# A macaron block on eight cores: another order in its front, and a softplus sum on GpSimd

## What was changed

The sums for the thresholds are accumulated in PSUM by two matmuls, in place of one matmul of two columns and a reduction by DVE. The first ternary block is made in two halves. The fourth hidden block is put ahead of the sum for the projection weights. The statistics of the third half (`stats(2)`) stand ahead of the last remainder. The rows of the mixer's first half are transposed into two banks by feature halves, with a copy for each, and the products of the first half wait for each copy by itself. One tap of the first block is put ahead of `normed(3)`. In the softplus, ACT makes the exponential ahead of the positive part, GpSimd adds the two, and DVE has one operation less. The second store is split into two, one issued by ACT.

```diff
@@ sync
-            for h in range(2):
-                sp.wait_ge(s_x, TILES + (h + 1) * HT)
-                sp.dma_start(out[:, h * HT * DM:(h + 1) * HT * DM], flat(x3)[:, h * HT * DM:(h + 1) * HT * DM]).then_inc(s_out, 16)
-            sp.wait_ge(s_out, 16 * 2)
+            sp.wait_ge(s_x, TILES + HT)
+            sp.dma_start(out[:, 0:HT * DM], flat(x3)[:, 0:HT * DM]).then_inc(s_out, 16)
+            sp.wait_ge(s_x, 2 * TILES)
+            sp.dma_start(out[:, (TILES - 1) * DM:TILES * DM], flat(x3)[:, (TILES - 1) * DM:TILES * DM]).then_inc(s_out, 16)
+            sp.wait_ge(s_out, 16 * 3)
@@ gpsimd, behind the first half's taps
+                    pool.wait_ge(s_dta, 2)
+                    pool.wait_ge(s_dte, 1)
+                    nc.gpsimd.tensor_tensor(dt_sum[:, :], dt_pos[:, :], dt_exp[:, :], ALU.add).then_inc(s_both, 1)
@@ scalar
-            high(2)
+            high_of_first_rows()
+            # for k in range(KX):
+            #     act.wait_ge(s_turn, k + 1)
+            #     nc.scalar.activation(xm[:, k, 0:HALF], ps_rows[k], ACT.Copy).then_inc(s_rows, 1)
...
             nc.scalar.activation(dt_abs[:, :], ps_dt, ACT.Abs, bias=dt_bias_sb[:, 0:1]).then_inc(s_dta, 1)
+            act.wait_ge(s_dta, 1)
+            nc.scalar.activation(dt_exp[:, :], dt_abs[:, :], ACT.Exp, scale=-1.0).then_inc(s_dte, 1)
             nc.scalar.activation(dt_pos[:, :], ps_dt, ACT.Relu, bias=dt_bias_sb[:, 0:1]).then_inc(s_dta, 1)
-            act.wait_ge(s_dta, 2)
-            nc.scalar.activation(dt_exp[:, :], dt_abs[:, :], ACT.Exp, scale=-1.0).then_inc(s_dte, 1)
...
+            act.wait_ge(s_x, 2 * TILES - 1)
+            act.dma_start(out[:, HT * DM:(TILES - 1) * DM], flat(x3)[:, HT * DM:(TILES - 1) * DM]).then_inc(s_out, 16)
@@ vector, threshold
-                nc.vector.tensor_reduce(s[:, 0:1], ps_tot[:, at:at + 2], axis=AX.X, op=ALU.add).then_inc(red, 1)
-                dve.wait_ge(red, 1)
                 half = 0.5 / (DM * HID)
-                nc.vector.tensor_scalar(s[:, 1:2], s[:, 0:1], half, FFN_EPS / 2, ALU.mult, ALU.add).then_inc(thr, 1)
+                nc.vector.tensor_scalar(s[:, 1:2], ps_tot[:, at:at + 1], half, FFN_EPS / 2, ALU.mult, ALU.add).then_inc(thr, 1)
@@ vector
-            fc_ternary(0)
+            fc_ternary(0, 0)
+            fc_ternary(0, 1)
...
+            stats(2)
             hidden(1, 3)
-            stats(2)
             normed(2)
             moments(1)
             less_mean(1)
             added(1)
             stats(3)
             dve.wait_ge(s_expa, 1)
             nc.vector.tensor_scalar(neg_a[:, :], a_log_sb, -1.0, None, ALU.mult).then_inc(s_prep, 1)
+            taps(0, 0, 1, 1)
             normed(3)
-            taps(0, 0)
+            taps(0, 0, 2)
             taps(3, 0)
             taps(4, 0)
...
             nc.vector.tensor_scalar(dt_one[:, :], dt_exp[:, :], 1.0, None, ALU.add).then_inc(s_one, 1)
-            nc.vector.scalar_tensor_tensor(dt_fix[:, :], dt_one[:, :], -1.0, dt_exp[:, :], ALU.add, ALU.subtract).then_inc(s_dts, 1)
-            nc.vector.tensor_tensor(dt_sum[:, :], dt_pos[:, :], dt_fix[:, :], ALU.subtract).then_inc(s_dts, 1)
-            nc.vector.tensor_tensor(dt[:, :], dt_ln[:, :], dt_sum[:, :], ALU.add).then_inc(s_dts, 1)
+            dve.wait_ge(s_both, 1)
+            nc.vector.scalar_tensor_tensor(dt_fix[:, :], dt_one[:, :], -1.0, dt_sum[:, :], ALU.add, ALU.subtract).then_inc(s_dts, 1)
+            nc.vector.tensor_tensor(dt[:, :], dt_ln[:, :], dt_fix[:, :], ALU.subtract).then_inc(s_dts, 1)
@@ tensor
-            nc.tensor.matmul(ps_tot[:, 0:2], ones_sb[:, :], fc_abs[:, :], start=True, stop=True).then_inc(s_tot, 1)
+            for k in range(2):
+                last = nc.tensor.matmul(ps_tot[:, 0:1], ones_sb[:, :], fc_abs[:, k:k + 1], start=(k == 0), stop=(k == 1))
+            last.then_inc(s_tot, 1)
...
+            hidden(0, 3)
             pe.wait_ge(s_abs2, 2)
-            nc.tensor.matmul(ps_tot[:, 4:6], ones_sb[:, :], proj_abs[:, :], start=True, stop=True).then_inc(s_tot2, 1)
-            hidden(0, 3)
+            for k in range(2):
+                last = nc.tensor.matmul(ps_tot[:, 4:5], ones_sb[:, :], proj_abs[:, k:k + 1], start=(k == 0), stop=(k == 1))
+            last.then_inc(s_tot2, 1)
...
-            turn_rows(2)
+            turn_first_rows()
+            # pe.wait_ge(s_xn, HT * 3); pe.wait_ge(s_gelu, 2 * PAIRS); pe.wait_ge(s_x, HT)
+            # for k in range(KX):
+            #     for e in range(HT):
+            #         last = nc.tensor.transpose(ps_rows[k][:, e * P:(e + 1) * P], xn[:, e, k * P:(k + 1) * P], ident_sb[:, :])
+            #     last.then_inc(s_turn, 1)
@@ tensor, product_xbc
                 for e, (k, w, x) in enumerate(PARTS):
+                    if h == 0:
+                        pe.wait_ge(s_rows, k + 1)
```

More of the change, by code:

```diff
@@ L153, in macaron_kernel @@
         ps_cb, ps_bT, ps_o = ps_c[:, 0:P], ps_c[:, P:2 * P], ps_c[:, 2 * P:2 * P + DM]
+        ps_rows = [ps_n[:, 0:HALF], ps_s[:, 0:HALF]]
         ps_tot, ps_colsum, ps_dt = ps_c, ps_y[:, 0:DM], ps_c[:, 0:HALF]
@@ L167, in macaron_kernel @@
         s_ones, s_consts, s_probe = sem("s_ones"), sem("s_consts"), sem("s_probe")
-        s_abs, s_tot, s_red, s_thr, s_tern_fc, s_tern_proj, s_colsum, s_wsum, s_mask = (
-            sem("s_abs"), sem("s_tot"), sem("s_red"), sem("s_thr"), sem("s_tern_fc"), sem("s_tern_proj"),
+        s_abs, s_tot, s_thr, s_tern_fc, s_tern_proj, s_colsum, s_wsum, s_mask = (
+            sem("s_abs"), sem("s_tot"), sem("s_thr"), sem("s_tern_fc"), sem("s_tern_proj"),
             sem("s_colsum"), sem("s_wsum"), sem("s_mask"))
-        s_abs2, s_tot2, s_red2, s_thr2, s_fcs, s_sign, s_sign2 = sem("s_abs2"), sem("s_tot2"), sem("s_red2"), sem("s_thr2"), sem("s_fcs"), sem("s_sign"), sem("s_sign2")
+        s_abs2, s_tot2, s_thr2, s_fcs, s_sign, s_sign2 = sem("s_abs2"), sem("s_tot2"), sem("s_thr2"), sem("s_fcs"), sem("s_sign"), sem("s_sign2")
         s_wout, s_expa, s_prep = sem("s_wout"), sem("s_expa"), sem("s_prep")
@@ L183, in macaron_kernel @@
             sem("s_sdt"), sem("s_diag"), sem("s_eT"), sem("s_eTc"), sem("s_hopT"))
-        s_mean = sem("s_mean")
+        s_mean, s_turn, s_rows = sem("s_mean"), sem("s_turn"), sem("s_rows")
         s_product, s_added = sem("s_product"), sem("s_added")
@@ L192, in macaron_kernel @@
             sem("s_state"), sem("s_carried"), sem("s_y"))
-        s_dz, s_gz = sem("s_dz"), sem("s_gz")
+        s_dz, s_gz, s_both = sem("s_dz"), sem("s_gz"), sem("s_both")
         s_skip, s_yg, s_sq, s_rb, s_rr, s_pg, s_ygT, s_po, s_x2, s_out = (
@@ L248, in decay_of, with turned_before @@
             return decayT[:, at:at + HEADS]
+        def turned_before(u):
+            return u - (u > 2)
         def since(eng, sem, value):
@@ L388, in high @@
             def high(u):
-                act.wait_ge(s_xT, u + 1)
+                act.wait_ge(s_xT, turned_before(u) + 1)
                 h = u % 2
@@ L394, in high, with high_of_first_rows @@
                 nc.scalar.activation(dst[:, :, part], halves(rows_bank(u)), ACT.Copy).then_inc(s_xhi, 1)
+            def high_of_first_rows():
+                for k in range(KX):
+                    act.wait_ge(s_turn, k + 1)
+                    nc.scalar.activation(xm[:, k, 0:HALF], ps_rows[k], ACT.Copy).then_inc(s_rows, 1)
             def gelu(r, j):
@@ L648, in normed @@
                 dve.wait_ge(s_rstd, u + 1)
-                since(dve, s_xT, u - 1)
+                if u == 4:
+                    dve.wait_ge(s_turn, KX)
+                else:
+                    since(dve, s_xT, turned_before(u - 1))
                 for e in range(HT):
@@ L656, in rest @@
                 part = slice(h * HALF, (h + 1) * HALF)
-                dve.wait_ge(s_xhi, u + 1)
+                dve.wait_ge(s_xhi, turned_before(u) + 1)
                 nc.vector.tensor_tensor(xlo[stage][:, :, part], halves(rows_bank(u)), xhi[stage][:, :, part], ALU.subtract).then_inc(s_xlo, 1)
@@ L698, in less_mean @@
                 if r >= 4:
-                    dve.wait_ge(s_out, 16 * 2)
+                    dve.wait_ge(s_out, 16 * 3)
                 for e in range(HT):
@@ L714, in added, with threshold @@
                                                    ALU.mult, ALU.add).then_inc(s_x, 1)
-            def threshold(s, tot, red, thr, at):
+            def threshold(s, tot, thr, at):
                 dve.wait_ge(tot, 1)
-                nc.vector.tensor_reduce(s[:, 0:1], ps_tot[:, at:at + 2], axis=AX.X, op=ALU.add).then_inc(red, 1)
-                dve.wait_ge(red, 1)
                 half = 0.5 / (DM * HID)
-                nc.vector.tensor_scalar(s[:, 1:2], s[:, 0:1], half, FFN_EPS / 2, ALU.mult, ALU.add).then_inc(thr, 1)
+                nc.vector.tensor_scalar(s[:, 1:2], ps_tot[:, at:at + 1], half, FFN_EPS / 2, ALU.mult, ALU.add).then_inc(thr, 1)
                 dve.wait_ge(thr, 1)
@@ L736, in _, with fc_ternary @@
             magnitude(w_fc_mag[:, 1, :], w_fc_raw[:, 1, :], fc_abs[:, 1:2], s_abs)
```

(55 more changed lines are left out.)

## What the kernel has to compute

```python
x = x + 0.5 * ffn(layernorm(x), w_fc, w_proj)        # ternary weights, gelu, a second norm inside
x = x + mixer(layernorm(x), ...)                     # a state space mixer
x = x + 0.5 * ffn(layernorm(x), w_fc, w_proj)

def ternarize_weights(w):                            # of ffn
    gamma = jnp.mean(jnp.abs(w))
    return jnp.sign(jnp.round(w / (gamma + EPS))) * gamma

# mixer, u is the normed x
zxbcdt = u @ in_proj_w.T
z, xBC, dt_raw = jnp.split(zxbcdt, [D_INNER, D_INNER + CONV_DIM], axis=-1)
xBC = silu(causal_conv_4_taps(xBC) + conv_b)
x, B, C = jnp.split(xBC, [D_INNER, D_INNER + D_STATE], axis=-1)
dt = jax.nn.softplus(dt_raw + dt_bias)
A = -jnp.exp(A_log)
y = chunked_scan(x, dt, A, B, C) + x * D
yg = y * silu(z)
return rmsnorm(yg) * norm_weight @ out_proj_w.T
```

## Baseline

| | before |
|---|---|
| time, median of 3 runs | 109.52 us |
| profiled execution, its own time | 110.3 us |
| span of its slowest core (core 2) | 108.4 us |
| spans of the 8 cores | 106.5 to 108.4 us |
| TensorE (PE) busy | 93.9 us (87%) |
| VectorE (DVE) busy | 81.3 us (75%) |
| ScalarE (ACT) busy | 64.7 us (60%) |
| GpSimd (POOL) busy | 34.6 us (32%) |
| stores of `out` | 2 of 256 KB, 3.9 us each from issue to landing |

### Its profile

One profiled execution on the slowest core, in us unless ns is written; L12 is line 12 of the kernel. 1 busy time (PEld: TensorE's weight loads), 2 busy tenths in 40 slices (PEclk: granted clock), 3 DMA queues, 4 the chain that ended last, 5 costly groups with the idle time before them and its releaser, 6 DMA issues. The chain is left out here.

```text
span 108.4 us, 2123 instructions; the slowest of 8 cores (106.5 to 108.4 us)
## 1 busy us (share of the span) xinstructions
PE 93.9 (87%) x769; PEld 60.1 (55%) x769; DVE 81.3 (75%) x209; ACT 64.7 (60%) x125; POOL 34.6 (32%) x49
## 2 busy tenths in 40 slices
PE   5976699999976999999989999997999999999200
PEld 2323278778745867844544352863658767786100
DVE  0586798968969699899899788689665675298920
ACT  4414999995962857899993771234019942973000
POOL 2050000003022260048599859954502040020200
PEclk9999999999999999999999999999999999999955
DMA  3989999100000000000000000000000000000230
GB/s 86 262 254 307 309 339 299 43 0 3 9 0 0 0 6 0 0 0 0 0 0 0 0 0 0 0 9 3 0 0 0 0 6 0 0 6 3 99 101 12
DMA packets 1167, 5.84 MB, mean 54 GB/s; under 512 B 128, under 2 KB 128, under 8 KB 640
## 3 DMA queue, kind: packets, MB, share of 16 engines
q1 hardware_dynamic: 1152, 5.66, 17.2%
HBM read 5.13 MB, written 0.52 MB: 52 GB/s over the span
## 5 line engine op out<-in xcount | busy, mean ns | idle before, releaser
L664 DVE SCALAR_TENSOR_TENSOR gates<-g,fc_s,gates 128x512 f16<-128x512 f32 x16 | 11.7, 748 | 5.2 <-ACT gates L410 5.2
L286 POOL TENSOR_TENSOR g_rstd<-g_eps,neg_half 128x2 f32<-128x2 f32 x4 | 3.2, 800 | 34.1 <-DVE g_eps L689 34.1
L1037 PE MATMUL ps_a<-xhi,w_fc_tern 128*128 128x256 f16 x52 | 11.9, 273 | 0.6 <-DVE w_fc_tern L743 0.4
L1039 PE MATMUL ps_a<-xlo,w_fc_tern 128*128 128x256 f16 x52 | 11.8, 273 | 0.0
L400 ACT ACTIVATE g<-ps_a,fc_s 128x512 f32<-128x512 f32 x13 | 8.7, 675 | 5.0 <-PE ps_a L1039 5.0
L410 ACT ACTIVATE gates<-g,fc_s 128x512 f16<-128x512 f32 x16 | 11.4, 719 | 0.4
L1083 PE MATMUL ps_q<-ones_f 128*128 128x512 f16 x27 | 8.2, 438 | 2.3 <-POOL w_proj_tern L275 1.3
L281 POOL TENSOR_TENSOR xrstd<-xvar,neg_half 128x2 f32<-128x2 f32 x6 | 4.7, 782 | 14.5 <-DVE xvar L639 14.5
L1071 PE MATMUL ps_p<-w_proj_tern,gates 128*128 128x257 f16 x64 | 8.5, 276 | 0.0
L1071 PE MATMUL ps_q<-w_proj_tern,gates 128*128 128x257 f16 x64 | 8.5, 275 | 0.0
L1269 PE MATMUL ps_c<-tail_sb,ygT 128*128 128x256 f32 x32 | 8.1, 392 | 0.0
(11 more groups left out here) (195 smaller groups left out, 228.4 us busy)
## 6 DMA issues: line engine op xcount, KB each, us to landing
w_in_raw<-in_w_in SPq DMA_DIRECT2D x1, 1344.0 KB, 14.7
tail_sb<-in_tail SPq DMA_DIRECT2D x1, 1042.0 KB, 17.4
w_fc_raw<-in_w_fc SPq DMA_DIRECT2D x1, 1024.0 KB, 8.7
w_proj_raw<-in_w_proj SPq DMA_DIRECT2D x1, 1024.0 KB, 11.3
out<-x SPq DMA_DIRECT2D x2, 256.0 KB, 3.9
front_sb<-in_front SPq DMA_DIRECT2D x1, 320.0 KB, 3.3
front_sb<-in_front SPq DMA_DIRECT2D x1, 256.0 KB, 3.5
```

The costliest lines, as they stand in the source:

```text
L286: nc.gpsimd.tensor_tensor(g_rstd[:, r % 2, :], g_eps[:, r % 2, :], neg_half[:, :], ALU.pow).then_inc(s_grs, 1)
L664: nc.vector.scalar_tensor_tensor(pair_view(glo, r, j), halves(g[:, i % 3, :]), g_scale, pair_view(ghi, r, j), ALU.mult, ALU.subtract).then ...
L1037: nc.tensor.matmul(bank[:, b * HALF:(b + 1) * HALF], w_fc_tern[:, k, cols], xhi[STAGE[u]][:, k, tok], start=(k == 0), stop=False)
L1039: last = nc.tensor.matmul(bank[:, b * HALF:(b + 1) * HALF], w_fc_tern[:, k, cols], xlo[STAGE[u]][:, k, tok], start=False, stop=(k == KX - 1))
```

## Forecast, written ahead of the run

No single engine was taken to bound the kernel, with work handed between DVE, ACT and TensorE. Terms summed to 1.65 us; the scan would swallow some, leaving 1.3 us: 108.2 us, range 107.4 to 109.1 us.

## Measured

The edit cost 0.56% of the run time.

The changed kernel takes 110.39 us (median of 20 runs, 109.44 to 119.6) beside 109.56 us before (20 runs). The ratio is 1.0056, 95% interval 1.0032 to 1.0081: slower by about 0.6%, where 1.3 us less was forecast.

A forecast was written before the change was run, and what follows sets the result against it.

The forecast's parts named there:

- the split store: At the kernel's end: the smaller last store may return 0.2 us.
- The fourth hidden block ahead of the projection's sum: First feed-forward part: fills TensorE's 0.51 us idle before the projection weights' sum; blocks behind start about 0.4 us earlier.
- the four small matmuls: Threshold sums in PSUM: a 0.16 us reduction goes but small float32 matmuls double, so counted as nothing.
- The statistics ahead of the last remainder: Turn to the mixer: the 0.75 us remainder moves into DVE's 0.80 us wait, worth up to 0.66 us, counted 0.4 us.
- The prediction's fear: Turn to the mixer: the last projection block comes later and holds TensorE, so 0.4 us counted instead of 0.66 us.
- Transposes and copies by feature halves: Before the mixer's first product: two transposes and half a copy instead of four and a whole one, 0.35 us.
- The moved tap and the softplus: Second half's rows and softplus: tap fits DVE's 0.75 us wait, a 0.43 us DVE step goes to GpSimd; together 0.3 us.
- The way to the slower side that the prediction named: Projection block holds TensorE, mixer gains nothing, doubled sums and GpSimd's later sum add 0.4 us: 109.9 us; slower chance 0.09.

## Afterwards

### Why the prediction was wrong

The forecast was 1.3 us faster, 108.2 us, and the measured change is 0.6% slower, 110.39 beside 109.56 us. **The main cause of that outcome is the way the result is stored at the end.** With the two stores of before put back, the changed kernel takes 1.0006 times the time of before; the new stores alone in the old kernel take 1.0047 times, and the whole change 1.0056 times. Two steps of the prediction failed. It counted the split store as 0.2 us of gain, because the last store is half as large, and the split store is what costs the 0.6%. And it summed 1.45 us of shorter waits ahead of the end, of which nothing is left: counted from the first ternary weights on the same core, the last pair of row updates starts after 90.34 us, before 90.33 us.

**The store.** First, the half store hardly lands sooner: 2.8 to 3.0 us from issue to landing on the four quickest cores, beside 2.8 to 3.3 us for the whole store on seven cores before. On all eight cores its last nine packets (of 144) start only when an 8 KB packet of the instruction queue ends, on these four cores 1.8 to 2.0 us behind the issue, and for the whole store of before it was 1.7 to 1.9 us: half the bytes do not end that wait sooner. With three stores issued by the sync engine the mean core's span is even 0.23 us longer than with the two old ones (107.39 and 107.16 us).

Second, on the other four cores of the profiled execution these nine packets came 1.2 to 1.7 us behind the rest, each time exactly when an instruction packet of 1.3 to 2.0 us ended. The time is that of the slowest core, and 21% of all cores ended at 108 us or later, so most runs had at least one. Putting a store on ACT also moved ACT's closing branch behind the wait for the last rows but one, and with it another 8 KB instruction packet, from ahead of the first store to beside the last one. How the loss divides is not settled. In time, the late branch alone, with the old stores, costs a ratio of 1.0027 and made no late packets in two profiles; the three small stores without it cost 1.0008; both together, with no store by ACT, cost 1.0054; the intervals of these overlap at their edges. In the mean span, beside the kernel before on the same chip, the three cost 0.11, 0.27 and 0.43 us (about 0.1 us either way), and late packets were found on 10 of 32 profiled cores with three stores and on 2 of 48 with two. So the late packets come with the small stores, the late branch may add a little, and ACT's issuing is not needed. What makes an instruction packet long or late (it took 0.6 to 0.8 us in the kernel before), and whether it is the number, the size or the overlap of the stores that matters, is not shown. The Trainium skill says in "DMA: Bandwidth & Descriptors", section "Queues, rings and completion order", that each DMA engine serves its queues in turn and changes between them at packet boundaries; the nine packets that start as the long packet ends agree with it. That an instruction packet lasts 2 us is this trace's number.

**The front.** With the old stores the rest of the change is at 1.0006. Term by term:

- **The fourth hidden block ahead of the projection's sum, 0.4 us.** Mis-sized, and its gain was not kept. The hole of 0.51 us (of the weight load; the matmul row beside it had 0.23 us) is filled. But TensorE now waits 0.34 us in front of its second block, as DVE takes 0.88 us for the first ternary block in two halves where it took 0.75, and the four small matmuls, which were given nothing, hold TensorE 0.12 us longer than the two (0.37 us from their start to the next block, was 0.25). So the block behind them starts only 0.22 us earlier (17.24 us, was 17.46), and 0.2 us is left at the column sums (24.52, was 24.74, medians). The small sum itself comes at 16.87 us (was 16.34), and the ternary weights behind it 0.46 us later (17.68, was 17.22). Then DVE stands 0.42 us (0.41 to 0.45 us on all cores) in front of the first mean subtraction, in which the profile shows it waiting for nothing; before it had no such gap, nor has the old kernel with the new stores. That takes the 0.2 us back and as much again. Its cause stays open.
- **The statistics ahead of the last remainder, 0.4 us.** The step that failed is that the remainder would fit into DVE's 0.80 us wait for free. It runs beside GpSimd's power, and that power then takes 1.12 us, alone 0.69 us. In the traces of a kernel with this order put back it is 0.69 us again, and the normed rows come 0.10 us later than with the new order, measured from the first ternary weights. The two powers that ran beside such a remainder before the change, one of the second norm and one of the last part's rows, took 1.13 us too. The Trainium skill, "GPSIMD Engine Reference", section "Specifications", has GpSimd share its SBUF interfaces with the Vector Engine and names DVE instructions with two inputs in SBUF among those that contend; this remainder is one, and the trace agrees with 0.43 us. The prediction's fear that TensorE would be held by the later projection block did come true (0.99 us of idle before it): the block ends 0.03 us after the rows are written, on all cores. So a power of 0.69 us would not have let TensorE start on the rows sooner either: they would have been ready 0.46 us before it was free (an estimate from these rows). The prediction took 0.26 us off its 0.66 us for this.
- **Transposes and copies by feature halves, 0.35 us.** The mechanism is right: from the first transpose to the first product it is 1.00 us, before 1.43 us, a gain of 0.43 us. But TensorE gives it back at the second half's rows, for which it now waits 0.44 us where it had not waited. The end of this stretch is set by DVE's chain from the first normed rows to the second ones, 5.99 us both before (31.79 to 37.78) and after (32.01 to 38.00). The step that failed is the path: a gain of TensorE was counted where DVE's chain ends last.
- **The moved tap and the softplus, 0.3 us.** Behind the second rows TensorE runs without a hole up to the decays, so what DVE saves is not on the path. From the first ternary weights `dt` does come 0.13 us sooner (31.46 us, was 31.59), but the transposes of the decays come after 37.34 us, before 37.33. The new softplus is not what saves it: GpSimd's sum starts when ACT's positive part is done, takes 0.73 us, and DVE waits 0.88 us for it; with the old softplus put back `dt` came another 0.10 us sooner, and the time was 0.9983 of before, within the interval of the rest.

The way to the slower side that the prediction named (the projection block that holds TensorE, plus the sums) put the danger in the front. The block did hold TensorE, but the front came out even; the loss was in a term of 0.2 us that had been given no second look. So that the time fell on the slower side is not that rival come true.

### What to carry to other kernels

A wait or a DMA issue added to an engine near its end also delays its closing branch and the instruction fetch behind it: look where the fetches of the last few microseconds fall before splitting the last store, and judge the split on all cores, since the slowest one is the time. When an operation is to fill another engine's wait, check that it does not slow the engine waited for. To compare two profiles, count from an early event of the same core: before the change it brings the first normed rows of the eight cores together to 0.01 us, where their bare times differ by 0.5 us. And a gain on TensorE in front of a hand-over counts only if the chain that delivers the next input also shortens.

### What the runs showed of the hardware

- An instruction packet of 8 KB took 0.3 to 2.0 us. The last nine of a store's 144 packets start when it ends, on all cores of the changed kernel's profile: 1.2 to 1.7 us behind the rest on four of them, 0.35 to 0.67 us on the others.
- A last store of 128 KB with another of 128 KB issued 0.4 us before it needs nearly as long from issue to landing as one of 256 KB (2.8 to 3.0 and 2.8 to 3.3 us on the cores without late packets).
- GpSimd's power on 128x2 elements takes 0.69 us alone and 1.12 us beside a DVE operation on two SBUF inputs of 128x512. Beside mean subtractions that read PSUM and one SBUF input it stays at 0.69 us.
